# Ordering TensorE's work by array shape, with the FFN's second half as a chain of its own and idle gaps filled with matmuls

## The diff under test

PE's choice: a rank is lowered by 0.87 if the piece has the shape of array that PE used last (scores, pv or full). Scores have rank 0.22 if ACT has less than 0.12 us of work left, else 1.26; pv ranks 2.17, a quad that would be alone ranks 3. A unit may be one bank (LEAST 1), the ring has 16 slots, not 18. The FFN's second transposes and `down` leave the `ffn` chain for a chain `downs`, with three buffers `hq` in place of two; the window that sets the FFN's pace moves from 90-280 to 152-227 us. Where PE would be idle for over 0.7 us in the plan, matmuls of `ident16` into a free bank are put in. DVE may wait for a better-ranked piece (PATIENCE). In rope the keys' last steps precede the queries', and the keys' transposes wait for those steps alone.

```diff
-UNIT, LEAST = 3, 2
-RING = 18
+UNIT, LEAST = 3, 1
+RING, HQ = 16, 3
...
-PATIENCE = 0
-HELP_LATE, HELP_BUSY = 0.6, 0.1
+PATIENCE = {"start": 3.27, "middle": 0.66, "tail": 0.63}
+RANK = {"turns": 0.72, "between": 0.59, "post": 2.31, "final": 0.79, "local": 2.2, "local_last": 0.61,
+        "keys_soon": 1.83, "keys": 1.67, "ffn_late": 1.37, "ffn": 2.71, "downs_held": 0.81, "downs": 3, "qk": 0.22,
+        "qk_early": 1.26, "pv": 2.17, "pv_single": 3, "pv_lag": 1.99}
+SAME_MODE, SCORES_AHEAD, PV_HOLD = 0.87, 0.12, 10
+HELP_LATE, HELP_BUSY = -0.08, 0.1
+IDLE, IDLE_END, IDLE_EACH = 0.7, 0.3, 0.22
+CONSTS_SEEN = 2.2
-FFN_FROM, FFN_TO = 90.0, 280.0
-QK_RANK, PV_RANK = 1.0, 1.1
-BLOCK_PACE, KEYS_LEAD = 0.55, 20.0
+FFN_FROM, FFN_TO = 152.38, 226.71
+BLOCK_PACE, KEYS_LEAD = 0.91, 76.88
...
-        ffn += [("turn_h", u, 0), ("turn_h", u, 1), ("down", u)]
+    downs = [x for u in range(NT // 2) for x in (("turn_h", u, 0), ("turn_h", u, 1), ("down", u))]
...
-Q_NORMED, K_NORMED, K_HIGH, Q_HIGH, K_LOW, K_WIDE, Q_LOW, Q_TWICE = range(16, 24)
+K_NORMED, Q_NORMED, K_HIGH, K_LOW, K_WIDE, Q_HIGH, Q_LOW, Q_TWICE = range(16, 24)
...
+    def scores_left(self, t):
+        waiting = sum(0.05 + u["width"] * len(u["blocks"]) / 1200 for u in self.units[len(self.exp_end):])
+        return max(self.free["ACT"] - t, 0.0) + waiting
...
-            found.append((QK_RANK, 0.0, "qk", None))
+            rank = RANK["qk" if self.scores_left(t) < SCORES_AHEAD else "qk_early"]
+            found.append((rank - SAME_MODE * (self.last_mode == "qk"), 0.0, "qk", None))
...
-                found.append((0.5 if lag > 0.6 * RING else PV_RANK, ready, "pv", None))
+                single = lag < PV_HOLD and not self.part and self.next_block < RG * len(self.quads)
+                rank = RANK["pv_lag" if lag > 0.6 * RING else "pv_single" if single else "pv"]
+                found.append((rank - SAME_MODE * (self.last_mode == "pv"), ready, "pv", None))
...
-                found.append((self.pressing(name, item, "PE"), ready, name, (item, part)))
+                found.append((self.pressing(name, item, "PE") - SAME_MODE * (self.last_mode == "full"), ready, name, (item, part)))
         if not found:
             return False
+        self.keep_busy(t)
...
+    def keep_busy(self, t):
+        b = min(range(BANKS), key=lambda i: self.bank_free[i])
+        since = max(self.free["PE"], CONSTS_SEEN, self.bank_free[b])
+        n = int((t - since - IDLE_END) / IDLE_EACH)
+        if t - since > IDLE and n > 0:
+            self.order["PE"].append(("idle", n, b, self.bank_user[b]))
+            self.last_mode = "full"
...
+        if name == "downs":
+            held = self.place["ffn"]["u"] - item[1] + 1 >= HQ
+            return RANK["downs_held" if held else "downs"]
...
-        soon = t + PATIENCE * steps(best[3])[best[4]][0]
+        left = self.coming["global"] or self.next_block < RG * len(self.quads)
+        soon = t + PATIENCE["start" if not self.units else "middle" if left else "tail"] * steps(best[3])[best[4]][0]
...
+                if what[0] == "idle":
+                    _, n, bank, user = what
...
+                    wide = ident16[:].rearrange("p (a n) -> p a n", a=1).to_broadcast([P, BANK // P, P])
+                    for _ in range(n):
+                        nc.tensor.matmul(scores[:, bank, :], ident16[:], wide, start=True, stop=True, skip_group_check=True)
+                    continue
...
-                    for signal, count in seen.item("rope", k, c):
+                    for signal, count in seen.step(("rope", k, c), K_WIDE):
```

More of the change, by code:

```diff
@@ L53 @@
 PE_SEEN, ACT_SEEN, DVE_SEEN, POOL_SEEN, DMA_SEEN = 0.25, 0.2, 0.08, 0.12, 0.1
+ACT_TAIL = 0.08
 MODE_SWITCH = {"qk": 0.107, "pv": 0.14, "full": 0.1}
-PATIENCE = 0
-HELP_LATE, HELP_BUSY = 0.6, 0.1
+PATIENCE = {"start": 3.27, "middle": 0.66, "tail": 0.63}
[6 more added lines that the diff above has]
+CONSTS_SEEN = 2.2
 F32_TURN, F16_TURN = 0.12, 0.057
-FFN_FROM, FFN_TO = 90.0, 280.0
-QK_RANK, PV_RANK = 1.0, 1.1
-BLOCK_PACE, KEYS_LEAD = 0.55, 20.0
+FFN_FROM, FFN_TO = 152.38, 226.71
+BLOCK_PACE, KEYS_LEAD = 0.91, 76.88
 X_LOADED = (4.8, 5.6, 6.3, 7.0)
@@ L193, in make_chains @@
             ffn += ffn_before(u + 1) + ffn_gates(u + 1)
-        ffn += [("turn_h", u, 0), ("turn_h", u, 1), ("down", u)]
+    downs = [x for u in range(NT // 2) for x in (("turn_h", u, 0), ("turn_h", u, 1), ("down", u))]
     roots = {k: [("root", k, c) for c in range(NC)] for k in ("global", "local")}
-    return {"key_roots": roots["global"], "value_roots": roots["local"], "turns": [], "between": between, "post": post, "local": local, "keys": keys, "ffn": ffn, "final": final}
-RSQRT = 9
+    return {"key_roots": roots["global"], "value_roots": roots["local"], "turns": [], "between": between, "post": post, "local": local, "keys": keys, "ffn": ffn, "downs": downs, "final": final}
+RSQRT, QUANT_END = 9, 9
 def f32_mm(n):
@@ L262, in rope_steps @@
     made += [(small, (i - 1,)) for i in range(10, 16)]
-    return made + [(one(q), (ADD, LAST_ROOT)), (one(k), (ADD, LAST_ROOT)), (two(k), (K_NORMED,), act(k)),
-                   (two(q), (Q_NORMED,), act(q)), (one(k), (K_HIGH,)), (four(8 * 2 * k), (K_HIGH, K_LOW), act(8 * 2 * k)),
-                   (one(q), (Q_HIGH,)), (four(2 * q), (Q_HIGH, Q_LOW), act(2 * q))]
+    return made + [(one(k), (ADD, LAST_ROOT)), (one(q), (ADD, LAST_ROOT)), (two(k), (K_NORMED,), act(k)), (one(k), (K_HIGH,)),
+                   (four(8 * 2 * k), (K_HIGH, K_LOW), act(8 * 2 * k)), (two(q), (Q_NORMED,), act(q)), (one(q), (Q_HIGH,)), (four(2 * q), (Q_HIGH, Q_LOW), act(2 * q))]
 def steps(item):
@@ L328, in __init__ @@
         self.place = {name: {e: 0 for e in ("PE", "DVE")} for name in self.chains}
+        self.place["ffn"]["u"] = -1
         self.at = {}
@@ L407, in pe_ready @@
                 return 1e9
-            return self.seen("DVE", ("rope", k, c))
+            return self.op_done.get((("rope", k, c), K_WIDE), 1e9)
         if kind == "wo_turn":
@@ L438, in step_ready @@
             t = self.seen("ACT", item)
+        elif kind == "quant_h" and op == QUANT_END and item[1] >= HQ:
+            t = max(self.seen("DVE", ("turn_h", item[1] - HQ, i)) for i in range(2))
         elif kind == "q_turn":
@@ L616, in pressing @@
         now = max(self.free["PE"], self.free["DVE"])
[L617 to L620, removed]
+        if name in ("turns", "between", "post", "final"):
+            return RANK[name]
         if name == "key_roots":
@@ L625, in pressing @@
         if name == "local":
-            return 0.8 if item[-1] == NC - 1 or item[2:3] == (NC - 1,) else 1.3
+            return RANK["local_last" if item[-1] == NC - 1 or item[2:3] == (NC - 1,) else "local"]
         if name == "keys":
@@ L630, in pressing @@
             ahead += sum(RG * len(group_quads(*x)) for x in self.coming["global"] if x[1] < c)
-            return 0.9 if ahead * BLOCK_PACE < KEYS_LEAD else 1.5
+            return RANK["keys_soon" if ahead * BLOCK_PACE < KEYS_LEAD else "keys"]
+        if name == "downs":
+            held = self.place["ffn"]["u"] - item[1] + 1 >= HQ
+            return RANK["downs_held" if held else "downs"]
         late = self.ffn_made / self.ffn_total < (now - FFN_FROM) / (FFN_TO - FFN_FROM)
-        return 1.2 if late else 3.0
+        return RANK["ffn_late" if late else "ffn"]
     def act_step(self, t):
@@ L653, in activate @@
             self.order["ACT"].append(item)
-            end = t + 0.12 + FF / 1200
-            self.mark("ACT", end + ACT_SEEN, "ACT", item)
+            end = t + 0.05 + FF / 1200
+            self.mark("ACT", end + ACT_TAIL + ACT_SEEN, "ACT", item)
         else:
@@ L659, in activate @@
             self.order["ACT"].append(("exp", n))
-            end = t + 0.122 + u["width"] * len(u["blocks"]) / 1200
-            self.exp_end.append(end + ACT_SEEN)
+            end = t + 0.05 + u["width"] * len(u["blocks"]) / 1200
+            seen = end + ACT_TAIL + ACT_SEEN
+            self.exp_end.append(seen)
             for i in range(len(u["blocks"])):
-                self.bank_free[u["bank"] + i] = end + ACT_SEEN
-            self.times.append(end + ACT_SEEN)
+                self.bank_free[u["bank"] + i] = seen
+            self.times.append(seen)
         self.free["ACT"] = end
@@ L684, in help_step @@
         self.order["ACT"].append((item, op))
-        self.free["ACT"] = t + steps(item)[op][2]
-        self.step_made(name, item, op, self.free["ACT"] + ACT_SEEN)
+        self.free["ACT"] = t + steps(item)[op][2] - 0.11
+        self.step_made(name, item, op, t + steps(item)[op][2] + ACT_SEEN - 0.04)
         if pe_parts(item):
@@ L694, in step_made @@
         self.ffn_made += name == "ffn"
+        if item[0] == "quant_h":
+            self.place["ffn"]["u"] = item[1]
         if op + 1 < len(steps(item)):
@@ L845, in build @@
         h2 = sb("h2", [P, FF])
-        hq = sb("hq", [P, 2, 2 * FF])
+        hq = sb("hq", [P, HQ, 2 * FF])
```

(19 more changed lines are left out.)

## The computation

```python
xn = _layernorm(x)                       # x: 1 x 2048 x 128
# attention half: two attentions after one another, 16 heads of 8, 4 kv heads
a = xn + global_latent_attn(rmsnorm(xn, norm1_w), ...)   # causal, all 2048 keys
a = a + local_gqa_attn(rmsnorm(a, norm2_w), ...)         # causal, window of 32
# each: q, k through rope and qk_norm, softmax(q k / sqrt(8)) v, then @ wo
# FFN half: every input and weight is quantized to FP4 in blocks of 16 and back
gate, y = fp4_linear(xn, w_gate), fp4_linear(xn, w_up)   # 128 -> 352
f = fp4_linear(silu(gate) * y, w_down)                   # 352 -> 128
out = x + a + f
```

## Where the time went without the edit

| | before |
|---|---|
| median of 3 runs | 380.2 us (379.66 to 381.94) |
| profiled execution | 379.01 us, span 377.2 us |
| PE busy | 328.8 us (87%), 4,382 matmuls |
| ACT busy | 298.1 us (79%), of it 200 exps with 265.4 us |
| DVE busy | 264.1 us (70%) |
| pv matmuls (L1227) | 2,304, 16 to a quad, 144 quads |
| chain that ended last | PE 53%, DVE 39%, issue 3% |
| granted PE clock, mean | 0.974 |

### Profiler output for the unedited kernel

The page is one execution under the profiler, slowest core; times in us unless marked ns, Lnnn a source line. Parts: engine busy times, 40 slices in busy tenths (PEclk is TensorE's granted clock), DMA queues, the critical chain, the costliest instruction groups (busy, mean ns, idle before and its releaser), DMA issues.

```text
span 377.2 us, 10182 instructions
## 1 busy us (share of the span) xinstructions
PE 328.8 (87%) x4382; PEld 170.3 (45%) x4382; DVE 264.1 (70%) x718; ACT 298.1 (79%) x271; POOL 9.7 (3%) x34
## 2 busy tenths in 40 slices
PE   1318978999999999999998899999999999995585
PEld 1214544544445443445436344534334544764554
DVE  4799899459999235359999959111821299999885
ACT  1218879999988999999986899999999999363341
POOL 7200000000000000000000000000000000000000
PEclk9999999999999999999999999999999999999658
DMA  7100000000000000000000000000000001000100
GB/s 199 32 1 2 2 3 3 2 2 2 2 3 2 2 2 2 3 2 2 3 2 2 0 2 2 3 3 2 2 2 2 2 2 30 3 3 2 49 8 28
DMA packets 6674, 3.86 MB, mean 10 GB/s; under 512 B 1062, under 2 KB 6502, under 8 KB 6630
## 3 DMA queue, kind: packets, MB, share of 16 engines
q1 hardware_dynamic: 5766, 2.73, 2.6%
q10 hardware_dynamic: 864, 0.49, 0.4%
HBM read 2.17 MB, written 1.05 MB: 9 GB/s over the span
## 4 chain that ended last, share of the span: by engine, by line
PE 53%; DVE 39%; issue 3%; DMA 2%; SPq 1%; ACT 1%; DVEq 0%
PE o_acc L1227 26%; PE scores L1186 10%; PE scores L1352 4%; PE scores L1371 3%; DVE qs L1418 2%; PE scores L1282 2%; DVE q_tmp L1426 2%; DVE QT_global L1639 2%; DVE q_tmp L1434 2%; DVE q_tmp L1432 2%; DMA hq<-in_L_ffn_w_gate 2%; DVE o_sb L1576 1%; PE scores L1360 1%; DVE QT_local L1639 1%; DVE q_tmp L1428 1%
## 5 line engine op out<-in xcount | busy, mean ns | idle before, releaser
L1136 ACT ACTIVATE probs<-scores 128x1536 f32<-128x1536 f32 (+1 forms) x200 | 265.4, 1415 | 20.8 <-PE scores L1191 8.4
L1227 PE MATMUL o_acc<-probs,Vg 128*32 128x256 f32 (+1 forms) x2304 | 149.2, 375 | 0.8 <-DVE nu_global L1397 0.7
L1227 PEld LDWEIGHTS o_acc<-probs,Vg 128*32 128x32 f32 x2304 | 59.1, 109 | 53.1 <-issue 24.9
L1186 PE MATMUL scores<-QT_global,KT_g 32*128 32x512 f16 (+3 forms) x640 | 73.2, 356 | 3.2 <-ACT probs L1136 2.4
L1186 PEld LDWEIGHTS scores<-QT_global,KT_g 32*128 32x128 f16 x640 | 19.0, 92 | 62.1 <-issue 37.0
L1352 PE MATMUL scores<-wguT,xqT 128*128 128x352 f32 x64 | 26.9, 506 | 2.8 <-DVE KT_l L1617 1.2
L1711 DVE SCALAR_TENSOR_TENSOR h<-t_gate,scores 128x352 f32<-128x352 f32 x16 | 8.1, 509 | 20.3 <-ACT t_gate L1146 20.2
L1576 DVE STREAM_TRANSPOSE o_sb<-o_acc 128x512 f32<-128x512 f32 x16 | 11.4, 713 | 13.6 <-PE o_acc L1227 13.3
L1734 DVE TENSOR_TENSOR x_sb<-x_sb,scores 128x256 f32<-128x256 f32 x8 | 3.3, 415 | 23.7 <-PE scores L1371 23.6
L1371 PE MATMUL scores<-wdT,hqT 128*128 128x128 f32 (+1 forms) x96 | 15.5, 306 | 4.1 <-DVE nt_local L1403 4.0
L1371 PEld LDWEIGHTS scores<-wdT,hqT 128*128 128x128 f32 (+1 forms) x96 | 13.0, 208 | 7.8 <-DVE hqT L1617 4.6
(11 more groups left out here) (192 smaller groups left out, 417.8 us busy)
## 6 DMA issues: line engine op xcount, KB each, us to landing
x_sb<-in_L_attn_hidden SPq DMA_DIRECT2D x4, 256.0 KB, 4.1
out<-x_sb SPq DMA_DIRECT2D x4, 256.0 KB, 2.3
rope_sb<-rope_tables ACTq DMA_DIRECT2D x1, 256.0 KB, 3.7
hq<-in_L_ffn_w_gate SPq DMA_DIRECT2D x1, 176.0 KB
hq<-in_L_ffn_w_up SPq DMA_DIRECT2D x1, 176.0 KB
wd_raw<-in_L_ffn_w_down SPq DMA_DIRECT2D x1, 176.0 KB, 5.6
l_wq_raw<-in_L_attn_l_wq ACTq DMA_DIRECT2D x1, 64.0 KB, 3.5
g_wq_raw<-in_L_attn_g_wq SPq DMA_DIRECT2D x1, 64.0 KB, 3.2
```

The lines of the kernel that those rows point to most:

```text
L1136: nc.scalar.activation(probs[:, u["slot"]:u["slot"] + nb, 0:wide], scores[:, u["bank"]:u["bank"] + nb, 0:wide], ACT.Exp, scale=EXP_SCALE). ...
L1186: mm = nc.tensor.matmul(scores[:, u["bank"] + i, p.col:p.col + size], KT["global"][rows, p.g, 0, p.k0:p.k0 + P], qt[:, p.lo:p.hi], start=j ...
L1227: mm = nc.tensor.matmul(o_acc[RQ * i:RQ * (i + 1), lo:hi], v, probs[:, plan.slot_of[RG * n + i], at:at + hi - lo], start=q.first and part ...
```

## Forecast, written ahead of the run

The prediction took PE and ACT as the bound while attention runs, and DVE and PE's lowered clock in the tail. Its sum was 380 - 5 - 1 - 8 - 3 = 363 us, between 350 and 376.

## On the chip

Faster: a run takes 6.9% less time than it did.

| | before | after |
|---|---|---|
| median | 381.07 us (4 runs) | 354.78 us (4 runs, 354.40 to 354.80) |
| profiled execution | 379.01 us, span 377.2 | 354.80 us, span 352.9 |
| exps on ACT | 200, 265.4 us | 211, 265.5 us |
| DVE busy, 60 to 300 us | 146.53 us | 199.69 us |

The ratio is 0.931 (95% interval 0.9273 to 0.9347): 26 us less. The predicted 363 us was too high by 8.

A forecast was written before the change was run, and what follows sets the result against it.

The forecast's parts named there:

- The start: Start of the kernel: key transposes begun before the queries are finished, and DVE's patience, counted as 1 us.
- The clock: In the tail: filler matmuls lift PE's clock from 0.69; half of the time saved is on the path, 3 us.
- The tail's FFN: At the end: an earlier FFN window moves most of some 13 us of DVE quantization lines away, perhaps 8 us gained.
- the tail's sum: In the tail: 8 us from moved FFN work plus 3 us from the fillers' clock, 11 us together.
- The middle: While attention runs: grouping by array shape saves PE time, little shows because ACT idles only about a tenth; 5 us.
- 14 us saved on TensorE: In the attention: PE time given back if half of 144 score and value groups found a partner, some 14 us.
- The feared way to the other side: In the attention: late scores starve ACT, 20 us added, kernel ends at 389 us; chance of over 1% slower 0.08.

## Afterwards

### Why the prediction was right in direction and too small

- **Main cause.** The kernel became 26 us faster (381.07 to 354.78 us; 24.3 us between the two profiled spans). The largest part that runs show is work of the FFN, which left the start and the tail, where the attention stood behind it, for the middle, and the middle became 4.2 us shorter all the same. In the kernel before, leaving the quantization of the FFN's gate and up weights out of the start took 3.4 us off (376.66 us beside 380.53), and leaving out all FFN work of the last three pairs of token tiles took 7.0 us off (373.43 beside 380.65, interval 4.4 to 9.5). In the kernel after, with 17 of these weight quantization steps put back among the first chunk's steps and nothing else changed, the time was 363.38 us, 8.6 us more, and the first exp came 8.7 us later. The filler matmuls come second: without them the kernel after took 360.24 us, 5.5 us more. About 7 of the 24 us are isolated by no run: some 1.6 of the 7.2 gained before the first exp, and some 5 of the 12.9 gained behind the last chunk's global output. The parts were measured in different kernels, so their sum is an estimate.
- **The start, the step that failed.** The prediction counted 1 us for it, for the keys' earlier transposes and VectorE's patience. It was 7.2 us (first exp at 30.58, then 23.40). The prediction has no term for VectorE's rows there. Between 11.70 and 28 us they hold 17 quantization steps of two FFN weights among the steps of the first rope, and VectorE, in its fixed order, first stood 2.45 us for the load of one of these weights (kernel before; start, duration, and in brackets the wait ahead and its releaser):

```profile
11.70 0.68 DVE L1418 TENSOR_REDUCE qs<-hq 88x32 f32<-88x512 f32 x1 [2.45 <-DMA hq<-in_L_ffn_w_gate]
...
20.61 0.69 DVE L1435 TENSOR_TENSOR hq<-q_tmp,qs 88x512 f32<-88x512 f32 x1
...
27.63 0.42 DVE L1430 TENSOR_SCALAR q_tmp<-q_tmp 88x512 f32<-88x512 f32 x1
27.97 2.48 DVE L1639 STREAM_TRANSPOSE QT_global<-q_stack_global 128x512 f16<-128x512 f16 x4
```

  A delay there goes to the end: with those steps put back into the kernel after, the stretch from the first exp to the last chunk's global output took 292.50 us, against 292.63 without.
- **The clock: too small, and in the wrong place.** The fillers were to give back 3 us in the tail. Without them the kernel after took 5.5 us more, but of the 4.7 us seen in its trace 2.2 lie before the first exp, 1.7 between it and the last chunk's global output, and 0.8 behind that. Four transposes at the start took 1.11 us without fillers and 0.66 with them. The Trainium skill, "TensorE: Matmul & The Clock Gate", section "What's actually happening", says that the clock follows how busy the array has lately been; these durations agree. In the tail, from the last chunk's first local query transpose to the end, the kernel took 19.09 us before, 18.85 after, and 19.70 after without fillers: its matmuls fell to the lower level again (clock 0.82 in the mean).
- **The tail's FFN: 8 us forecast, and the reason only half right.** The prediction took VectorE's quantization steps for two pairs of FFN tiles as the bound, since VectorE was 14.98 of 15 us busy. Leaving those steps out moved nothing (381.49 us beside 380.53): TensorE's FFN matmuls then held the same chain. With the whole FFN of these pairs left out the kernel took 4.2 us less, with three pairs 7.0. From the last chunk's global output to its first local query transpose 12.7 us were gained, so the tail's sum came out (11 us forecast with the clock, 12.9 measured) in part by luck: some 5 us of it no run explains. A busy engine in a fixed order isn't yet the bound.
- **The middle: the number right, the path only in part.** 5 us were forecast, 4.2 came. The prediction let 14 us saved on TensorE show as 5, since ScalarE would limit the rest. The 14 were too many. Counted in the traces, TensorE's changes of array shape between the first exp and the last chunk's global output fell from 418 to 375, and the same 2,304 matmuls with the values took 149.2 us before and 143.4 after (before, then after: busy us, mean ns, idle time ahead):

```profile
L1227 PE MATMUL o_acc<-probs,Vg 128*32 128x256 f32 (+1 forms) x2304 | 149.2, 375 | 0.8 <-DVE nu_global L1397 0.7
L1258 PE MATMUL o_acc<-probs,Vg 128*32 128x256 f32 (+1 forms) x2304 | 143.4, 372 | 0.1
```

  And more than a third of TensorE's time shows: with 41 small matmuls put between paired score units TensorE was 9.5 us longer busy and the kernel took 362.17 us, 7.4 us more. By that price, 9.5 / 41 = 0.23 us for a break, 43 changes fewer are worth some 5 us, an estimate that gives each break two changes. That this paid for the FFN work which the middle took in fits TensorE's busy time there (285.06 us before, 284.68 after), but no run took the grouping out. Of the 4.2 us, 1.7 are the fillers'. So that the forecast's number came is partly luck. The Trainium skill, "TensorEngine Tiling (Array Packing)", section "Key Properties", says that a change of tiling mode drains the array; no run here shows the draining itself, but the 0.23 us for a break, with one matmul of 128 columns (sixteen transposes of that size take 1.05 us), are in line with it.
- **The feared way to the other side** was that scores made late would starve ScalarE: 0.1 us for each of 200 exps, 20 us in all. Exps grew from 200 to 211, their busy time from 265.4 to 265.5 us, and ScalarE's idle time ahead of them from 20.8 to 23.0 us: real, and small.

### What to carry to other kernels

Cut both spans at the same events before adding up terms: the start, the tail and the middle had different bounds here, and a delay at the start went to the end in full. Side work belongs where its engine idles; here the engine that was fuller in that stretch, TensorE, took its share without becoming busier. Leaving a suspected cost out is a cheap test of whether a full engine bounds a stretch, if the clock of the stretch is read with it.

### What the runs showed of the hardware that was not expected

- The granted-clock column can read 1.00 in the start while the matmuls run at half rate. In the kernel after without its filler matmuls it reads 1.00 in this window, and sixteen fp16 transposes take 1.87 us. The trace holds no clock record before 32.0 us:

```profile
20.00:30.00 10.00, 6.05 (x64) 4.25 (x68) 8.36 (x27) 8.15 (x8) 0.00 (x0) 1.00 0.00 1
```

  In the kernel before without the last two pairs' quantization, sixteen such transposes take 1.86 us, the clock records begin at 14.0 us, and the column reads 0.55:

```profile
20.00:40.00 20.00, 12.51 (x130) 7.77 (x133) 16.23 (x54) 10.61 (x9) 0.00 (x0) 0.55 0.01 1
```

  With fillers they take 1.05 us. At the start of these runs the durations tell the level, not the column.
- Work left out can come back through the clock: without the FFN of the last two pairs of tiles the last stretch of the kernel before, from the last local query transposes to the end, took 21.04 us at a clock of 0.50, with it 19.09 at 0.68 (one trace of each).
- With the fillers the kernel's time was steadier: 354.40 to 354.80 us in four runs with them, 358.52 to 361.30 in four without.
